# A two-mixture image block: eight squares of weights moved behind the attention's copies, and the second half of the second mixture taken as two image pairs

**Profile.** The page is one execution under the profiler, slowest core; times in us unless marked ns, Lnnn a source line. Parts: engine busy times, 40 slices in busy tenths (PEclk is TensorE's granted clock), DMA queues, the critical chain, the costliest instruction groups (busy, mean ns, idle before and its releaser), DMA issues. The chain is left out here.

```text
span 451.2 us, 7652 instructions
## 1 busy us (share of the span) xinstructions
PE 340.7 (76%) x3013; PEld 257.1 (57%) x3013; DVE 278.3 (62%) x494; ACT 237.8 (53%) x395; POOL 84.2 (19%) x76
## 2 busy tenths in 40 slices
PE   5999883911867996898988736699895889999233
PEld 2979872511234564565763532488484658999233
DVE  1137384394469879999865576568658757656200
ACT  3358358255576776888465633749534354434000
POOL 0000000000003000037800005750000002770372
PEclk9696598665899999999999967999998899999755
DMA  7991000000000101115530001220000101331321
GB/s 284 413 408 50 2 0 0 0 1 4 1 1 1 46 25 48 48 49 176 149 97 2 23 25 47 52 56 24 14 25 14 34 25 48 96 84 48 99 70 52
DMA packets 25417, 29.81 MB, mean 66 GB/s; under 512 B 2336, under 2 KB 20896, under 8 KB 25376
## 3 DMA queue, kind: packets, MB, share of 16 engines
q1 hardware_dynamic: 23328, 25.06, 16.6%
q0 software_dynamic: 2048, 4.20, 3.6%
HBM read 19.82 MB, written 9.44 MB: 65 GB/s over the span
## 5 line engine op out<-in xcount | busy, mean ns | idle before, releaser
L558 PE MATMUL psum<-WF,HTF 128*128 128x128 f16 x1536 | 108.9, 222 | 19.0 <-DVE HTF L1174 17.0
L558 PEld LDWEIGHTS psum<-WF,HTF 128*128 128x128 f16 x1536 | 96.9, 100 | 41.6 <-DVE HTF L1174 24.9
L548 PE MATMUL psum<-XGF,WF 128*128 128x256 f16 (+1 forms) x576 | 105.2, 311 | 10.3 <-DVE HTF L1183 5.9
L1379 POOL DMA_INDIRECT XC<-y_rows,row x32 | 33.1, 1033 | 215.9 <-DMA y_rows<-YS 207.4
L1183 DVE SCALAR_TENSOR_TENSOR HTF<-psum,HTF 128x512 f16<-128x512 f32 x64 | 44.0, 690 | 36.7 <-ACT HTF L847 36.5
L548 PEld LDWEIGHTS psum<-XGF,WF 128*128 128x128 f16 x576 | 51.1, 99 | 24.9 <-DVE HTF L1183 7.8
L832 ACT ACTIVATE H<-psum,sm,pre_scale 128x512 f32<-128x512 f32 x64 | 49.3, 774 | 28.6 <-PE psum L548 28.5
L847 ACT ACTIVATE HTF<-psum 128x512 f16<-128x512 f32 x64 | 38.0, 595 | 49.3 <-PE psum L548 49.3
L1174 DVE SCALAR_TENSOR_TENSOR HTF<-H,hid_scale,HTF 128x1024 f16<-128x1024 f32 x32 | 42.5, 1330 | 8.0 <-ACT HTF L838 4.9
L801 ACT ACTIVATE XGF<-psum 128x1024 f16<-128x1024 f32 x24 | 24.5, 1021 | 30.5 <-PE psum L530 29.8
L1379 POOL DMA_INDIRECT SQ<-y_rows,row x32 | 34.9, 1090 | 9.8 <-issue 9.8
(11 more groups left out here) (169 smaller groups left out, 460.3 us busy)
## 6 DMA issues: line engine op xcount, KB each, us to landing
WF<-in_l1w SPq DMA_DIRECT2D x16, 512.0 KB, 15.0
WF<-in_l0w SPq DMA_DIRECT2D x8, 512.0 KB, 11.4
y_rows<-YS SPq DMA_DIRECT2D x16, 256.0 KB, 2.3
y_rows<-YS SPq DMA_DIRECT2D x32, 128.0 KB, 1.8
X<-in_x SPq DMA_DIRECT2D x2, 512.0 KB, 5.3
out<-X SPq DMA_DIRECT2D x4, 256.0 KB, 2.5
sm<-in_small SPq DMA_DIRECT2D x1, 638.5 KB, 7.5
cst<-in_const SPq DMA_DIRECT2D x1, 576.0 KB, 9.2
```

What stands on the lines that cost most here:

```text
L548: last = mm(psum[:, bank * BANK + k * L.SPU:bank * BANK + (k + 1) * L.SPU], weight(L, e, wp, (st * L.CPS + k) * P), XG[:, xp, u * L.SPU:(u ...
L558: last = mm(psum[:, bank * BANK + t * P:bank * BANK + (t + 1) * P], HT[:, v, hp, ch * L.SPU + t * P:ch * L.SPU + (t + 1) * P], weight(L, e ...
L1379: nc.gpsimd.indirect_dma_start(out=buf[:, j, :], out_offset=None, in_=src, in_offset=bass.IndirectOffsetOnAxis(ap=at[:, j:j + 1], axis=0), ...
```

**Starting point.**

| | us |
|---|---|
| median of 3 runs | 448.42 |
| lowest and highest of the 3 | 446.86 and 452.09 |
| the profiled execution, its time | 453.0 |
| its span, first to last instruction | 451.2 |

**Computes.**

```python
x = x + _L0_conv_ref(_ln_c(x), ...)    # attention: squared, normalised q and k per image
t = t + _L0_ffn_ref(_ln_t(t), ...)     # 8 experts, two chosen per token, no capacity
x = x + _L1_conv_ref(_ln_c(x), ...)    # squeeze to 16 channels, 1x1 and 3x3 convolution
t = t + _L1_ffn_ref(_ln_t(t), ...)     # 16 experts, two chosen per token, capacity 64 per image
```

```python
expert_inputs = jnp.einsum('bnd,bnec->ebcd', x, dispatch)
hidden = jax.nn.relu(jnp.einsum('ebcd,edh->ebch', expert_inputs, w1))
expert_outputs = jnp.einsum('ebch,ehd->ebcd', hidden, w2)
output = jnp.einsum('ebcd,bnec->bnd', expert_outputs, combine)
```

**Change tried.** Two edits.

One: on ACT, the eight squares that stood ahead of the two attention copies now stand behind them.

```diff
-            squares(SQUARES[("attention", 0)])
             for g in range(G):
                 act.wait_ge(attn_done, g + 1)
                 op(SQ[:, g, :], V(g), ACT.Identity, bias=s("bv")).then_inc(attn_ready, 1)
+            squares(SQUARES[("attention", 0)])
```

```diff
+        pair_rows = [y_rows[1][1][0:E1 * P, :], y_rows[2][0][0:E1 * P, :]]
...
+            def store_pair(u):
+                q, e = divmod(2 * (u - E1), E1)
+                sp.wait_ge(ys_ready[1], u + 1)
+                sp.dma_start(pair_rows[q][e * P:(e + 2) * P, :].rearrange("(t p) d -> p t d", p=P),
+                             YS[:, u % 2, 0:2 * P].rearrange("p (t d) -> p t d", d=P)).then_inc(ys_stored[1][u % 2], 16)
...
+            def up_pair(t):
+                q, e = divmod(t - CHUNKS // 2, E1)
+                pe.wait_ge(w_low, 2 * (L1.id + e + 1))
+                bank, at = 4 + t % 2, (E1 + e) * L1.SPU + q * P
+                for k in range(HC):
+                    for n, (wp, xp) in enumerate(PARTS):
+                        last = mm(psum[:, bank * BANK + k * P:bank * BANK + (k + 1) * P], weight(L1, e, wp, k * P),
+                                  XG[:, xp, at:at + P], start=n == 0, stop=n == 2)
+                return last
+
+            def down_pair(t):
+                e, at = t % E1, (6 + t // 2 % 2) * BANK + t % 2 * P
+                for ch in range(HC):
+                    for n, (hp, wp) in enumerate(PARTS):
+                        last = mm(psum[:, at:at + P],
+                                  HT[:, t // 2 % 2, hp, (t % 2 * HC + ch) * P:(t % 2 * HC + ch + 1) * P],
+                                  weight(L1, e, wp, HID + ch * P), start=t % 2 == 0 and ch == 0 and n == 0,
+                                  stop=ch == HC - 1 and n == 2, skip_group_check=True)
+                return last
...
-                                        scalar=float(L.SPU), in1=rowwise(flat(mk, g, 0, 2, E), E), op0=ALU.mult,
+                                        scalar=float(P if i == 1 and g == 1 else L.SPU), in1=rowwise(flat(mk, g, 0, 2, E), E), op0=ALU.mult,
...
+                elif u >= L1.E:
+                    first = L1.id + 2 * u % E1
+                    v_.tensor_tensor(YS[:, v, 0:2 * P].rearrange("p (t d) -> p t d", d=P),
+                                     psum[:, bank * BANK:bank * BANK + 2 * P].rearrange("p (t d) -> p t d", d=P),
+                                     y_scale[:, first:first + 2].unsqueeze(2).broadcast_to([P, 2, P]), ALU.mult
+                                     ).then_inc(ys_ready[1], 1)
...
-                    for v in range(2):
-                        pool.wait_ge(ys_stored[i][v], 16 * (g + 1) * L.E // 2)
                     for j in range(TL):
+                        if j == 0 or (i == 1 and g == 1 and j == TL // 2):
+                            units = (g + 1) * L.E - (L.E // 2 if i == 1 and g == 1 and j == 0 else 0)
+                            for v in range(2):
+                                pool.wait_ge(ys_stored[i][v], 16 * units // 2)
```

More of the change, by code:

```diff
@@ L119, in metaformer @@
         W16 = WF[:].bitcast(F16)
-        image_at = sb("image_at", [P, 2, TL])
+        image_at = sb("image_at", [P, 3, TL])
         spare = sb("spare", [P, 4])
@@ L362, in _ @@
                     sp.dma_start(WF[:, BATCH[2][2] + k, :], l1w[EARLY + k]).then_inc(w_loaded[2], 16)
-            for u in range(G * E1):
+            for u in range(E1):
                 store_rows(L1, 1, u)
+            for u in range(E1, G * E1):
+                store_pair(u)
                 if u == G * E1 - 4:
@@ L562, in down, with chunk1_pairs @@
                 return last
+            def up_pair(t):
[16 more added lines that the diff above has]
+                return last
+            def chunk1_pairs(t):
+                c = t - LAG[1]
+                if CHUNKS // 2 <= c < CHUNKS:
+                    pe.wait_ge(lo_ready[1], c + 1)
+                    if c % 2 == 0:
+                        pe.wait_ge(ys_ready[1], c // 2 - 1)
+                    done = down_pair(c)
+                    if c % 2 == 1:
+                        done.then_inc(y_done[1], 1)
+                if CHUNKS // 2 <= t < CHUNKS:
+                    if t == CHUNKS // 2:
+                        pe.wait_ge(xgh_ready[1], 2 * IMG)
+                        pe.wait_ge(xgl_ready[1], 2 * IMG)
+                    pe.wait_ge(lo_ready[1], t - 1)
+                    up_pair(t).then_inc(up_done[1], 1)
             def chunk(L, i, t):
                 ns = HC // L.CPS
+                if i == 1 and t - LAG[1] >= CHUNKS // 2:
+                    return chunk1_pairs(t)
                 if LAG[i] <= t < CHUNKS + LAG[i]:
@@ L573, in chunk @@
                         done.then_inc(y_done[i], 1)
+                if i == 1 and t >= CHUNKS // 2:
+                    return chunk1_pairs(t)
                 if t < CHUNKS:
@@ L945, in _ @@
                     v_.memset(image_at[:, i, b * TPI:(b + 1) * TPI], float(b * cap))
+                    if i == 1:
+                        v_.memset(image_at[:, 2, b * TPI:(b + 1) * TPI], float(b % 2 * cap))
             dve.wait_ge(loaded, 16)
@@ L1124, in gates @@
                     last.then_inc(rows_ready[g], 1)
-                    rows(L, i, slot, top, row[:, g], 0, rs[:, g, 6:8, :], chained).then_inc(rows_ready[g], 1)
+                    rows(L, i + i * g, slot, top, row[:, g], 0, rs[:, g, 6:8, :], chained).then_inc(rows_ready[g], 1)
             def rows(L, i, slot, top, out, skip, tmp, chained):
@@ L1377, in _, with gather @@
         def _(pool):
-            def gather(buf, at, src, j, done):
+            def gather(buf, at, src, j, done, rows=ROWS // G):
                 nc.gpsimd.indirect_dma_start(
@@ L1381, in gather @@
                     in_offset=bass.IndirectOffsetOnAxis(ap=at[:, j:j + 1], axis=0),
-                    bounds_check=ROWS // G - 1, oob_is_err=False).then_inc(done, 16)
+                    bounds_check=rows - 1, oob_is_err=False).then_inc(done, 16)
             def gather_all(L, i):
@@ L1392, in gather_all @@
                                                 ).then_inc(diag_ready[g], 1)
-                    for v in range(2):
-                        pool.wait_ge(ys_stored[i][v], 16 * (g + 1) * L.E // 2)
                     for j in range(TL):
+                        if j == 0 or (i == 1 and g == 1 and j == TL // 2):
+                            units = (g + 1) * L.E - (L.E // 2 if i == 1 and g == 1 and j == 0 else 0)
+                            for v in range(2):
+                                pool.wait_ge(ys_stored[i][v], 16 * units // 2)
                         for k, buf in ((0, GA), (1, GB)):
-                            gather(buf[:, g], row[:, g, k, :], y_rows[i][g], j, gathered[g][j // 2])
+                            if i == 1 and g == 1:
+                                q = j // (TL // 2)
+                                gather(buf[:, g], row[:, g, k, :], pair_rows[q], j,
+                                       gathered[g][j // 2], E1 * P)
+                            else:
+                                gather(buf[:, g], row[:, g, k, :], y_rows[i][g], j, gathered[g][j // 2])
             def overflow_gather(g):
```

**After the run.** The kernel now needs 3.4% less time.

The changed kernel takes 435.44 us (median of 4 runs, 432.82 to 440.72), the kernel before in the same set 450.25 (4 runs, 446.86 to 452.90). The ratio is 0.9656, 95% interval 0.9548 to 0.9764, so it is faster by about 3.4%. Ratios in this text leave out executions more than 1.5% above the fastest of their kernel, so they can differ from the ratio of two medians. 431.2 was predicted, with 427.0 to 438.5 as the range. The profiled execution is the slowest of the four, 440.72 with a span of 438.9, so it is read here for its local distances and not for its total.

What follows compares the result with a forecast made beforehand. Idle PE, DVE and ACT behind ACT's early squares, and POOL's sixteen gathers at the end, were taken as the bounds. -7.1 + 0.3 - 10.4 = -17.2 us took the median 448.42 to 431.2, range 427.0 to 438.5.

Steps and rivals of the forecast that it cites:

- The squares (7.1 forecast): End of the attention: copies start ahead of ACT's eight squares, so DVE's token reduction comes 7.1 us earlier, carried to the end.
- the bound of 7.2: End of the attention: no more than 7.2 us can be gained, for ACT's own work stands in front.
- The rival with the clock falling all the same: Attention's projection: clock falls despite the shorter idle, so part one gives 5.9 us, total 432.4; chance 0.08.
- The rival that it is lost on the way: After the attention: a later step doesn't move, the early gain is lost, only the tail's 10.1 stays, total 438.3; chance 0.06.
- The ticks (0.3 forecast): Second mixture, second half, on PE: `up` goes from 0.66 to 0.67 over 32 ticks, +0.3 us.
- both rivals about PE's price: PE, ticks 32 to 63: weight loads exposed, +16.5 us, 447.4, or 110 ns per matmul, +21.1, 452.0; chance 0.04 each.
- The gathers (10.4 forecast): Kernel's end, POOL: eight gathers instead of sixteen stand behind the second wait, 10.4 us less.
- The rival that the tail doesn't move: Kernel's end: early gathers start late, all sixteen stay behind the last store, only part one less 0.3, 441.6; chance 0.04.
- the cost of the stores: Second mixture's end: row stores share DMA engines with early gathers; the last three come after them; no time was added.
- a store above 1.8: Kernel's end: one of the last three row stores taking above 1.8 us was named as a sign of being wrong.
- The sum: Whole kernel: -7.1 + 0.3 - 10.4 = -17.2 us, giving a median of 431.2.
- The base: Kernel before: median 448.42 of three runs, from 446.86 to 452.09, from which the forecast was reckoned.

Runs made afterwards that it cites:

- e8: The changed kernel with five squares instead of eight behind the attention's copies, the other three in later gaps: 435.92 us, ratio to before 0.9605.
- e5: The kernel before again, unchanged, run for another profile: 451.21 us.
- e1: The kernel before with edit one alone, the eight squares behind the attention's copies: 445.68 us, ratio to before 0.9895.
- e4: The changed kernel again, unchanged: 437.42 us, ratio to before 0.9725.
- e3: The changed kernel, but POOL waits for all 32 units before its first gather of the second half: 448.29 us, ratio to before 0.9939.
- e12: The changed kernel a third time, unchanged: 435.95 us, ratio to before 0.9625.
- e11: The changed kernel with the first half's output stored after the last rows, nothing else: 436.29 us, ratio to before 0.9661.
- e9: The changed kernel with squares split as in e8 and the first half's output stored after the last rows: 433.45 us, ratio to before 0.9613.
- e2: The kernel before with edit two alone, the image pairs, squares still ahead of the copies: 441.82 us, ratio to before 0.9792.
- e6: The kernel before once more, unchanged, run for its profile: 456.71 us.
- e7: The kernel before with edit one alone, as e1 again, run for a second profile: 448.93 us.
- e10: e9 with 22 further matmuls on PE, results unread, where it would wait in the second mixture's gating, dispatch and squeeze: 431.85 us, ratio to before 0.9543.

**Why the prediction was right, and where it missed.**

**The squares (7.1 forecast).** Right: 25.31 to 18.00 is 7.3 us, a tenth above the bound of 7.2 that it gave. The clock stayed up and ACT was the next bound, both as worked out; e8 takes ACT away and gets the next 1.5. The rival with the clock falling all the same didn't come about in any of the seven profiles of the first line. Had the clock risen sooner in the projection of before, as in e5 with 24.01, the edit would be worth 6.0.

**The gain on its way to the end.** The rival that it is lost on the way falls with e1, which by that rival gains nothing but was faster, 0.9895 with all of its interval below 1. The first result alone doesn't decide it: from the 450.25 of its own set the forecast would be 433.0 and that rival 440.1, and 435.44 lies between. That the whole 7.3 arrives is not shown: e1's ratio is worth 4.8, at most 0.0155 x 451.93 = 7.0, so by these times a part seems to be missing. Its two profiles have long middles (280.21, 279.46). The kernels with both edits have the same lists up to tick 32 but for four memsets, and their middles are as short as 276.44; so the profiles don't tie the length to the edit, and where such a part would go stays open.

**The ticks (0.3 forecast).** 46.03 - 45.54 = 0.49 over 31 distances, 0.016 a tick. The loads stay hidden, and both rivals about PE's price fall. The Trainium skill's "TensorE: Matmul & The Clock Gate", section "Back-to-back issue gap", has about 81 ns for such a stream; here both kinds of tick take 0.67 for 12 matmuls, 56 ns each, with a load of 98 ns in front of every one. The measurement decides.

**The gathers (10.4 forecast).** Right: 30.57 to 30.72 against 20.14 to 20.30 in the last stretch, 10.45, and 10.9 in the medians of e4 and e3. The rival that the tail doesn't move falls.

**The step that failed** is the cost of the stores, put at nothing because "the last three, on which the end rests, come after the early gathers". In five of the nine profiles with pairs the store of unit 29 took 3.5 to 3.9 instead of 1.86 and the last row copy stood behind it, 1.65 to 2.06 later than in the other four; in none of the five profiles without pairs did it. The prediction had named a store above 1.8 as a sign that it was wrong, but had no price for it and didn't see that the row copy, too, waits for a store two units back. That path had no slack before the change either. Unit 29's store in before's chain of waits:

```profile
418.57 1.81 DMA y_rows<-YS
```

It lands at 420.38, and the last row copy starts at 420.48; in the changed kernel it is 418.57 and 418.66.

At 5 of 9 times 1.8 the late store costs 1.0 us on average.

**The sum.** -17.2 was forecast. By their ratios the changed kernel (first result, e4, e12) and e11, which differs by the output alone, gain 15.5, 12.4, 16.9 and 15.3, in the mean 15.0. The measured terms give -7.3 + 0.5 - 10.45 + 1.0 = -16.3. The 1.3 left are less than one set's interval; whether they are the part of the squares' gain that e1 misses stays open.

**The base.** The median of three, 448.42, was a low one: 450.25 with one run more, 451.7 to 452.8 in the later sets. Of the 4.2 us between 431.2 and 435.44, 450.25 - 448.42 = 1.8 is this and the other 2.4 the sum. In this kernel executions differ by more than such a term before the change begins: the first normalised product of the attention, at 54.65 in before's profile, comes between 49.35 and 55.02 in the 14.

**What to carry to other kernels.**

Work that nobody needs yet belongs behind the copy that the next engine waits for, and only as much of it as that engine needs to come round: five squares here, not eight, by the local rows (the 1.5 us between them are too little for the whole time to show). When a queue of gathers at its own pace closes a kernel, cut the work before it so that a part of the rows is complete early; then look at the last buffer that turns round, for its store has become the chain. And before a difference of two profiles is explained, profile both kernels again: the largest difference here outside the two edits, 3.6 us, was mostly the clock in two squeezes, and that came and went in either kernel.

**What was not expected of the hardware.**

Between 40 and 55 us PE is busy for 3.7 to 5 of every 5 us, a part of it with matmuls of one column, but the granted clock is at its lower level, 1.2 GHz. Windows of the changed kernel:

```profile
40.00:45.00 5.00, 5.00 (x25) 5.00 (x25) 4.72 (x11) 3.78 (x14) 0.00 (x0) 0.50 0.00 2
45.00:50.00 5.00, 3.71 (x18) 3.63 (x18) 1.88 (x12) 3.47 (x8) 0.00 (x0) 0.50 0.00 0
50.00:55.00 5.00, 5.00 (x25) 5.00 (x25) 0.65 (x4) 0.17 (x1) 0.00 (x0) 0.50 0.02 5
```

Where the clock rises again differs between executions. The windows of 64 to 66 us, first of this profile, then of before's:

```profile
64.00:66.00 2.00, 2.00 (x11) 2.00 (x11) 1.01 (x2) 0.85 (x2) 0.00 (x0) 0.50 0.00 0
```

```profile
64.00:66.00 2.00, 0.95 (x3) 0.50 (x4) 2.00 (x3) 0.88 (x2) 0.00 (x0) 1.00 0.00 0
```

The two kernels do the same work up to there but for four memsets at the start, so the 1.39 us by which the changed one is late ahead of the copies isn't taken for the change's. In the 14 profiles the attention's first normalised product on the whole starts the later the longer the clock stood at 1.2 GHz ahead of it: at 49.35 after 15.4 us of it (e4), at 50.37 and 50.71 after 17.1 (e1, e9), at 54.63 to 55.02 after 26.1 to 26.9 (before, e2, e6, e7 and the changed kernel's first). The Trainium skill, in "TensorE: Matmul & The Clock Gate", section "What's actually happening", says that the number of slow matmuls varies from run to run; the 14 profiles agree.

In all eight profiles with pairs other than e10 one packet of the queue that the profile calls instruction, 16 KB long, runs beside the end of unit 29's store; in five of them that store is late. In e10, whose list has more instructions, and in the five profiles without pairs there is none there, and none is late. This is e9's, in the DMA view of 409.58 to 409.78, by queue: packets, MB, share of 16 engines' time:

```profile
q8 instruction: 1, 0.02, 29.0%
```

One engine is busy for 0.29 x 16 x 0.2 = 0.93 us with it, about half of what the store is late. The times of the single packets in the traces say more. Each store sends 256 data packets and gives 16 signals. In the five late stores 255 of the packets have begun 1.46 us after the store's start and 15 of the signals are there by 1.82, as in a store on time. The last signal comes 1.08 us behind the end of the instruction packet each time:

| us from the store's start | e2 | e3 | e8 | e9 | e12 |
|---|---|---|---|---|---|
| the instruction packet ends | 2.425 | 2.682 | 2.423 | 2.840 | 2.579 |
| the store has landed | 3.509 | 3.765 | 3.506 | 3.924 | 3.663 |

In the three that are on time beside such a packet (the first profile, e4, e11) it starts at 1.53, when all 256 data packets have begun.

Other stores do the same. Outside the first half's gathers (units 0 to 15 and 26 to 31) the 14 profiles hold 308 row stores. The 177 that have no such packet of 16 KB beside their first 2 us take 1.92 at most. The 51 in which one starts within the first 1.33 us all take over 2.2. All 60 that take over 2.2 have one and land 1.0 to 1.5 us behind its end; before's units 2, 7, 12 and 15 (3.22, 2.85, 2.28, 2.21) are among them. There no row copy waits for it: in all 14 profiles the only one that waits for a store is the last, in the five above. The 3.6 of the earlier trace rows, which the prediction read beside the gathers, is such a store too: unit 22's, 3.55, with a packet that ends at 2.34.

So in every profile the late stores go with this packet, and which unit is late goes with where it falls. That moving the packet would save the last row copy its wait is not shown: no kernel was tried that moves it alone. Nor is it shown what keeps the last data packet back in e9 before the instruction packet starts (1.91).
